# The plan and the eight gated experts, interleaved in periods of seven steps

**Profile.** The page is one execution under the profiler, slowest core; times in us unless marked ns, Lnnn a source line. Parts: engine busy times, 40 slices in busy tenths (PEclk is TensorE's granted clock), DMA queues, the critical chain, the costliest instruction groups (busy, mean ns, idle before and its releaser), DMA issues. The chain is left out here.

```text
span 325.7 us, 4440 instructions; the slowest of 8 cores (319.3 to 325.7 us)
## 1 busy us (share of the span) xinstructions
PE 274.4 (84%) x1488; PEld 180.4 (55%) x1488; DVE 221.3 (68%) x619; ACT 120.5 (37%) x224; POOL 75.3 (23%) x96
## 2 busy tenths in 40 slices
PE   8969989999968497888799999787987998979760
PEld 3535978987744354454456764353645645445350
DVE  3886552999975988989868654593996664006571
ACT  2671154545314124344463224211104466733410
POOL 3450061636500840000000000038443310110211
PEclk9999987999979779999999999899999999999995
DMA  6888899000000000000000000017867300000001
GB/s 181 224 246 196 183 318 336 28 1 2 0 1 2 0 0 1 0 2 0 0 0 1 0 2 1 0 31 165 193 149 160 85 4 0 2 3 0 0 2 39
DMA packets 15692, 20.83 MB, mean 64 GB/s; under 512 B 3600, under 2 KB 9888, under 8 KB 15664
## 3 DMA queue, kind: packets, MB, share of 16 engines
q1 hardware_dynamic: 14880, 19.37, 22.5%
q10 hardware_dynamic: 784, 1.11, 1.6%
HBM read 13.86 MB, written 0.26 MB: 43 GB/s over the span
## 5 line engine op out<-in xcount | busy, mean ns | idle before, releaser
L90 PE MATMUL bank<-ballast 128*128 128x512 bf16 x215 | 53.0, 395 | 4.8 <-DVE own_la_latent_peak L1371 1.8
L843 PE MATMUL bank<-XT_high,own_w_high 128*128 128x512 f32 x64 | 36.4, 568 | 3.2 <-PEq L161 3.2
L90 PEld LDWEIGHTS bank<-ballast 128*128 128x128 bf16 x215 | 21.2, 103 | 28.7 <-issue 8.6
L906 ACT ACTIVATE own_ffn_silu<-bank 128x512 f32<-128x512 f32 x32 | 18.7, 597 | 46.5 <-PE bank L843 46.4
L853 PE MATMUL bank<-own_ffn_product,own_w_raw 128*128 128x512 f32 x64 | 34.7, 630 | 0.2 <-ACT Z L900 0.2
L1371 DVE TENSOR_REDUCE own_la_latent_peak<-bank 128x1 f32<-128x512 f32 (+3 forms) x44 | 26.8, 638 | 11.4 <-PE bank L1216 11.1
L967 DVE TENSOR_TENSOR own_ffn_product<-own_ffn_silu,bank 128x512 f32<-128x512 f32 x32 | 21.7, 682 | 11.4 <-DVE XB L954 5.7
L1330 ACT ACTIVATE own_la_prob<-bank 128x512 f32<-128x512 f32 (+1 forms) x44 | 23.0, 559 | 16.5 <-PE bank L1240 11.0
L843 PE MATMUL bank<-XT_low,own_w_high 128*128 128x512 f32 x64 | 26.1, 409 | 0.0
L843 PE MATMUL bank<-XT_high,own_w_low 128*128 128x512 f32 x64 | 26.0, 406 | 0.0
L1132 POOL TENSOR_TENSOR own_la_parts<-own_la_kr,own_la_parts 128x512 fp32r<-128x512 f32 x2 | 2.6, 1281 | 100.4 <-ACT own_la_parts L1343 100.4
(11 more groups left out here) (323 smaller groups left out, 572.6 us busy)
## 6 DMA issues: line engine op xcount, KB each, us to landing
own_w_raw<-in_ffn_w SPq DMA_DIRECT2D x8, 768.0 KB, 14.1
own_la_stack<-own_la_parts SPq DMA_DIRECT2D x20, 128.0 KB, 2.6
own_la_stack<-Z SPq DMA_DIRECT2D x20, 128.0 KB, 2.5
X<-in_x SPq DMA_DIRECT2D x8, 256.0 KB, 7.0
w_wk<-in_wk SPq DMA_DIRECT2D x1, 512.0 KB, 6.5
w_wqT<-in_wqT SPq DMA_DIRECT2D x1, 512.0 KB, 6.2
w_wv<-in_wv SPq DMA_DIRECT2D x1, 512.0 KB, 6.7
w_wo<-in_wo SPq DMA_DIRECT2D x1, 512.0 KB, 6.6
```

The costliest lines, as they stand in the source:

```text
L90: self.nc.tensor.matmul(bank[:, :], self.ballast[:, 0:P], self.ballast[:, :], start=True, stop=True)
L843: last = nc.tensor.matmul(o[:, :], matrix[of_weight][:, e, c * P:(c + 1) * P], p.XT_parts[of_token][:, :], start=(i == 0), stop=(i == len( ...
L906: a(silu[n % 2][:, :], bank[n % PAIRS_UP * 2][:, :], ACT.Silu).then_inc(S["silued"], 1)
```

**Starting point.**

| quantity | value |
|---|---|
| median of 3 runs | 331.24 us (329.23 to 337.29) |
| the profiled execution's own time | 327.67 us |
| its span on the slowest core (core 0) | 325.7 us |
| spans of the eight cores | 319.3 to 325.7 us |
| mean granted TensorE clock of the cores | 0.958 to 0.984 |
| PE busy over the span | 274.4 us (84%) |
| DVE busy over the span | 221.3 us (68%) |
| ACT busy over the span | 120.5 us (37%) |
| first product of `gated_experts` starts | 105.01 us |
| last product starts | 198.10 us |
| last `mix` starts | 202.75 us |

**Task.**

```python
la = -(xf @ gate_W.T) / 0.05
for _ in range(20):
    la = la - logsumexp(la, axis=-1, keepdims=True)
    la = la - logsumexp(la, axis=-2, keepdims=True)
pi = exp(la)
_, top_idx = top_k(pi, 2)
g = einsum('nd,efd->enf', xf, W_gate)        # 8 experts, 512 hidden each
u = einsum('nd,efd->enf', xf, W_up)
y = einsum('enf,edf->end', silu(g) * u, W_down)
for k in range(2):
    out = out + y[top_idx[:, k], arange(N)] * pi[:, k:k + 1]
```

**Patch.** The Sinkhorn iterations stand before the products of steps 0 and 2 to 5, 8 to 12, 15 to 19 and 22 to 25 (five steps with an iteration in seven), and each one's column total is placed two or three steps later on TensorE, behind the gate, the up or the down matmuls of that step (`TOTALED_AT`). The logarithms of a span are taken on ScalarE at steps 7, 14, 21 and 27, and VectorE takes them into `la` before the products of the same steps. Gate and up have banks of their own, two and three, and are signalled apart; there are three silu buffers, five product buffers, and the down matmuls follow four steps behind. The down matmul has the product tile as the stationary operand and the weights as the moving one, four matmuls of 128 columns for one of 512, so that the output comes with tokens on partitions and the transposes go. exp(la) is written a second time with experts outside (`eT`), and the row scaling writes `scaledT` from it, so that the column sum reads neighbouring elements. The weights of the mix are found at steps 27 to 29, and experts 0 and 1 are added at step 30, experts 2 to 6 at step 31, and expert 7 straight from PSUM at the end.

```diff
@@ -48,9 +48,9 @@
 ROWS = 3 * L1 + 2
 SPLIT = (("high", "high"), ("high", "low"), ("low", "high"))
 VW = 32
-MIX_STEP = 23
 UP_EARLY = FC
-FIRST_STEP, PACE = 0, (1, 1)
+PERIOD = 7
+TOTALED_AT = ((2, "gate"), (2, "up"), (2, "up"), (2, "down"), (3, "gate"))
 SPLIT_EARLY = B
 
 
...
@@ -665,11 +665,12 @@
         sb = lambda name, shape: p.sb(f"plan_{name}", shape, ctx=self.ctx)
         shape = [P, NT, E0]
         self.e, self.scaled = sb("e", shape), sb("scaled", shape)
+        self.eT, self.scaledT = sb("eT", [P, E0, NT]), sb("scaledT", [P, E0, NT])
         self.row, self.row_log, self.row_scale = (sb(k, [P, NT]) for k in ("row", "row_log", "row_scale"))
         self.col, self.col_max, self.col_log, self.col_scale = (sb(k, [P, E0]) for k in ("col", "col_max", "col_log", "col_scale"))
         self.total = p.bank[7][:, 64:64 + E0]
         self.S = {k: p.sem(f"plan_{k}") for k in ("row_shifted", "row_exped", "row_summed", "row_logged", "col_peaked", "col_maxed", "col_shifted",
-                                                  "col_exped", "col_summed", "col_totaled", "col_logged", "dve", "closed", "logged", "absorbed", "opened")}
+                                                  "col_exped", "col_summed", "col_totaled", "col_logged", "dve", "closed", "logged", "absorbed", "opened", "turned")}
         self.by_row = lambda x: x[:, :].unsqueeze(2).to_broadcast(shape)
         self.by_col = lambda x: x[:, :].unsqueeze(1).to_broadcast(shape)
         self.columns = lambda x: x[:].rearrange("p t e -> p e t")
@@ -677,6 +678,14 @@
         ends = np.cumsum(self.SPANS)
         self.span_end = {int(n) - 1: i for i, n in enumerate(ends)}
         self.span_start = {int(n) - s: i for i, (n, s) in enumerate(zip(ends, self.SPANS))}
+        self.step_of, self.total_at, self.absorb_at, self.log_at = [], {}, {}, {}
+        for span, n in enumerate(self.SPANS):
+            for k in range(n):
+                self.step_of.append(span * PERIOD + 1 + k if self.step_of else 0)
+                later, behind = TOTALED_AT[k]
+                self.total_at.setdefault((self.step_of[-1] + later, behind), []).append(len(self.step_of) - 1)
+            self.absorb_at[self.step_of[-1] + 2] = span
+            self.log_at[(span + 1) * PERIOD - (span == len(self.SPANS) - 1)] = span
 
...
         act.wait_ge(self.S["absorbed"], span + 1)
         self.nc.scalar.activation(self.e[:], self.p.la[:], ACT.Exp).then_inc(self.S["opened"], 1)
+        if span < len(self.SPANS):
+            self.nc.scalar.activation(self.eT[:], self.columns(self.p.la), ACT.Exp).then_inc(self.S["turned"], 1)
...
         c.link(v.reciprocal(self.row_scale[:, :], self.row[:, :]))
-        c.link(v.tensor_tensor(scaled[:], plan[:], self.by_row(self.row_scale), ALU.mult))
-        v.tensor_reduce(self.col[:, :], self.columns(scaled), AX, ALU.add).then_inc(S["col_summed"], 1)
+        if i in self.span_start:
+            dve.wait_ge(S["turned"], self.span_start[i] + 1)
+        c.link(v.tensor_tensor(self.scaledT[:], self.eT[:], self.row_scale[:, :].unsqueeze(1).to_broadcast([P, E0, NT]), ALU.mult))
+        v.tensor_reduce(self.col[:, :], self.scaledT[:], AX, ALU.add).then_inc(S["col_summed"], 1)
...
-    STEPS, RING, LAG, PAIRS_UP, Y = E0 * FC, 4, 3, 3, 6
-    silu, product = [sb(f"silu{i}", [P, T]) for i in range(2)], [sb(f"product{i}", [P, T]) for i in range(RING)]
-    yT, xn = p.Z[:].rearrange("p n d -> p (n d)").rearrange("p (e t) -> p e t", e=E0), p.x4
+    STEPS, SILUS, PRODUCTS, LAG, TAKE_LATER = E0 * FC, 3, 5, 4, 8
+    GATE, UP, Y, TURN = (0, 1), (2, 3, 4), (5, 6), 0
+    silu, product = [sb(f"silu{i}", [P, T]) for i in range(SILUS)], [sb(f"product{i}", [P, T]) for i in range(PRODUCTS)]
...
-    hooks = {}
-    if plan:
-        for i in range(plan.iterations):
-            hooks.setdefault(min(FIRST_STEP + i * PACE[0] // PACE[1], STEPS - 1), []).append(i)
-    TURN = 7
-
-    mix_at = {}
-    for i in range(E0):
-        mix_at.setdefault(max(MIX_STEP + i, (i + 1) * FC + LAG), []).append(i)
+    sums_at = {n: i for i, n in enumerate(plan.step_of)} if plan else {}
+    absorb_at, log_at, total_at = (plan.absorb_at, plan.log_at, plan.total_at) if plan else ({}, {}, {})
+    MIX_STEP = 27
+    MIXED_AT = {MIX_STEP + 3: (0, 1), MIX_STEP + 4: tuple(range(2, E0 - 1))}
 
...
-            def widen(n):
-
-                e, c, k = n // FC, n % FC, n % PAIRS_UP
-                if plan and c == 0:
-                    pe.wait_ge(p.w1_split, 2 * e + 2)
-                if n >= PAIRS_UP:
-                    pe.wait_ge(S["multiplied"], n - PAIRS_UP + 1)
-                for matrix, o in ((gate, bank[2 * k]), (up, bank[2 * k + 1])):
-                    for i, (of_weight, of_token) in enumerate(SPLIT):
-                        last = nc.tensor.matmul(o[:, :], matrix[of_weight][:, e, c * P:(c + 1) * P], p.XT_parts[of_token][:, :],
-                                                start=(i == 0), stop=(i == len(SPLIT) - 1))
-                last.then_inc(S["upped"], 1)
+            def three(o, matrix, n):
+
+                e, c = n // FC, n % FC
+                for i, (of_weight, of_token) in enumerate(SPLIT):
+                    last = nc.tensor.matmul(o[:, :], matrix[of_weight][:, e, c * P:(c + 1) * P], p.XT_parts[of_token][:, :],
+                                            start=(i == 0), stop=(i == len(SPLIT) - 1))
+                return last
+
+            def gate(n):
+
+                if plan and n % FC == 0:
+                    pe.wait_ge(p.w1_split, n // FC * 2 + 1)
+                if n >= len(GATE):
+                    pe.wait_ge(S["silued"], n - len(GATE) + 1)
+                three(bank[GATE[n % len(GATE)]], of_gate, n).then_inc(S["gated"], 1)
+
+            def up(n):
+
+                if plan and n % FC == 0:
+                    pe.wait_ge(p.w1_split, n // FC * 2 + 2)
+                if n >= len(UP):
+                    pe.wait_ge(S["multiplied"], n - len(UP) + 1)
+                three(bank[UP[n % len(UP)]], of_up, n).then_inc(S["upped"], 1)
 
             def narrow(n):
 
                 e, c = n // FC, n % FC
+                o = bank[Y[e % len(Y)]]
                 pe.wait_ge(S["multiplied"], n + 1)
-                if c == 0 and e:
-                    pe.wait_ge(S["y_taken"], e)
-                nc.tensor.matmul(bank[Y][:, :], down[:, e, c, :], product[n % RING][:, :], start=(c == 0), stop=(c == FC - 1)).then_inc(S["narrowed"], 1)
-
-            def turn(e):
-
-                pe.wait_ge(S["y_taken"], e + 1)
-                if e:
-                    pe.wait_ge(S["mixed"], e)
-                elif plan:
-                    pe.wait_ge(plan.S["logged"], len(plan.SPANS))
+                if c == 0 and e >= len(Y):
+                    pe.wait_ge(S["y_taken"], e - len(Y) + 1)
                 for t in range(TT):
-                    last = nc.tensor.transpose(bank[TURN][:, t * P:(t + 1) * P], yT[:, e, t * P:(t + 1) * P], p.ident[:, :])
-                last.then_inc(S["y_turned"], 1)
+                    of_tile = slice(t * P, (t + 1) * P)
+                    last = nc.tensor.matmul(o[:, of_tile], product[n % PRODUCTS][:, of_tile], down[:, e, c, :], start=(c == 0 and t == 0),
+                                            stop=(c == FC - 1 and t == TT - 1))
+                last.then_inc(S["narrowed"], 1)
+
+            def totals(n, behind):
+
+                for i in total_at.get((n, behind), ()):
+                    plan.pe_total(pe, plan.GUARDED + i)
 
             for n in range(STEPS):
-                widen(n)
-                if plan and n == 1:
-                    p.keep_running(bank[Y], 16)
-                for i in range(plan.GUARDED if plan and n == 1 else 0):
-                    plan.pe_total(pe, i)
-                    p.keep_running(bank[Y], 10)
-                for i in hooks.get(n - 1, ()):
-                    plan.pe_total(pe, plan.GUARDED + i)
+                if plan and n == 2:
+                    p.keep_running(bank[Y[0]], 16)
+                    for i in range(plan.GUARDED):
+                        plan.pe_total(pe, i)
+                    p.keep_running(bank[Y[0]], 14)
+                gate(n)
+                totals(n, "gate")
+                up(n)
+                totals(n, "up")
                 if n >= LAG:
                     narrow(n - LAG)
-                for e in mix_at.get(n, ()):
-                    turn(e)
-            for i in hooks.get(STEPS - 1, ()):
-                plan.pe_total(pe, plan.GUARDED + i)
+                totals(n, "down")
             for n in range(STEPS - LAG, STEPS):
                 narrow(n)
-            for e in sum((es for n, es in mix_at.items() if n >= STEPS), []):
-                turn(e)
-            p.keep_running(bank[0], 20)
+            p.keep_running(bank[1], 20)
             pe.wait_ge(S["normed"], 1)
...
-                a(yT[:, e, :], bank[Y][:, :], ACT.Copy).then_inc(S["y_taken"], 1)
```

(110 more changed lines are left out.)

**Estimate beforehand.** VectorE was taken to bound the expert stage while the plan is worked; with 19 iterations over 28 steps TensorE would, at 17.5 us per seven steps. The stage's mix ends 14 us earlier, nothing behind changes: 316 us, range 309 to 323.

**After the run.** Faster: a run takes 4.1% less time than it did.

| | before | after |
|---|---|---|
| median time | 332.31 us (4 runs, 329.23 to 337.29) | 318.04 us (4 runs, 315.54 to 318.53) |
| ratio | | 0.9585, 95% interval 0.9488 to 0.9683 |
| time of the profiled execution | 327.67 us | 317.84 us |
| span of the slowest core | 325.7 us | 316.2 us |
| PE, DVE, ACT busy on it | 274.4, 221.3, 120.5 us | 271.8, 216.9, 122.1 us |

The kernel became faster, by about 4%.

A forecast was written before the change was run, and what follows sets the result against it.

The forecast's parts named there:

- a stage that ends 14 us earlier: Expert stage: its mix ends near 190 instead of 203.9, 14 us less.
- VectorE bounds the steps with the plan, TensorE the others: Expert stage before: 19 steps go by VectorE's pace, 3.13 us with an iteration; 13 by TensorE's, 2.25 us each.
- After the change TensorE bounds the period, at 17.5 us: Seven steps with five iterations: TensorE needs 17.5 us, VectorE some 16.5 us.
- The first product stays where it was: Start of the expert stage: VectorE's first product stays near 105.0.
- The sum over neighbours saves 0.2 us: Each iteration on VectorE: about 0.2 us less for the column sum that reads neighbours.
- Behind the last product six mixes and some waits, 7.5 us: Stage end: last product near 182.5, then six mixes of 1.12 us and some waits, ending near 190.
- Nothing behind the stage changes: The part of the kernel behind the stage's mix: no change in time.
- The rival: TensorE stopped at totals in every step, 337 us: Totals ahead of VectorE stop TensorE's queue; all 32 steps take 3.13 us, about 337 us; chance of slower 0.04.

**Why the prediction was right.**

It forecast 316 us from a stage that ends 14 us earlier (the stage runs from VectorE's first reduction of the plan to the first layer norm statistic behind the last mix); the kernel took 318.04 us, and the stage became 13.5 us shorter. That the time came so close is in part luck. The 14 us taken off the median of 331.24 us give 317.2, and nothing says where the rest of the forecast comes from. And the medians fell by 14.3 us, though stage and what follows it explain 11.8: beside the kernels of the experiments the kernel before had medians of 330.35 and 329.23 us, not 332.31.

The main cause is TensorE's lead over the Sinkhorn sums. Before, VectorE did an iteration before each of the first 19 products, and TensorE stood in its queue at each column total: 3.13 us for a step whose matmuls take 2.25. Now five iterations are spread over seven steps, and their totals stand two or three steps later in TensorE's queue. So TensorE goes on with later steps while VectorE sums, up to three steps ahead, and in the two free steps VectorE draws level. TensorE is busy for 17.7 of the 18.05 us of such a period of seven steps. With the totals put one step behind, and all else as in the new kernel, the stage was 9.2 us longer and the time 327.57 us. With the spreading alone in the old order it was 3.6 us longer than before the change, and with tokens on partitions alone 3.3 us shorter. So the lead needs late totals, and what it brings beside the spreading is shown; late totals without the spreading, or with the banks and buffers of before, were not run.

Point by point:

- *VectorE bounds the steps with the plan, TensorE the others.* Right: tokens on partitions alone did not move the steps with the plan, and cut those with a mix from 2.69 to 2.28 us.
- *After the change TensorE bounds the period, at 17.5 us.* The engine was right; the period is 18.05. The down matmul in four cost no more than forecast (0.80 to 0.89 us a step; before it was 0.86, a step of 2.24 us less six matmuls of 0.23), and a total between running matmuls mostly 0.14 us, not 0.24. Undersized was what remains of waiting, for which the forecast had no term: at a span's end two exponentials and a table load on ScalarE (2.35 us) hold up the Silu that frees a bank, and TensorE stands for 0.5 us; one total in a period still comes 0.3 us ahead of its sum. VectorE, forecast at 16.5 us a period, is busy for 15.5 and waits up to 0.5 us for a total.
- *The first product stays where it was.* It came 0.6 us later after the plan's start (12.0 instead of 11.4 us on core 0), for the second exponential stands ahead of the first Silu; without that exponential it was back at 11.4, as a mean over the cores.
- *The sum over neighbours saves 0.2 us.* It does, 0.42 against 0.62 us, but VectorE no longer sets the pace: with one layout the kernel took 317.86 us, the period 18.0 and the stage 0.7 us less. This part of the change brings nothing.
- *Behind the last product six mixes and some waits, 7.5 us.* They take 7.96 us (184.19 to 192.15), and the stage on core 0 is 96.4 us long, as the forecast's end at 190 says too (190 less the plan's start at 93.6). Misses cancelled there: counted from the plan's start, the product of step 27 came 0.6 us late, the last four steps took 8.5 instead of 9.5 us, and the row of mixes 0.5 us more than forecast.
- *Nothing behind the stage changes.* This is the step that failed. That part took 1.7 us more. TensorE's ballast, matmuls that only keep it busy, starts behind the last down matmul and now ends 0.7 us ahead of the last mix; before, it ran on for 3.1 us behind it. So TensorE is idle for 4.47 us instead of 0.70, and the granted clock of the 12 us behind is 0.65, against 0.97 before. A ballast of 36 matmuls instead of 20 brought the clock there to 0.90 but not the time back: on five of eight cores instead of one the clock fell later, behind another wait. Why on these, the runs do not show. Cores with a clock of 1.00 in the 60 us behind the stage took 120.3 to 121.0 us for this part before the change and with the longer ballast alike; the new kernel has no such core.
- *The rival: TensorE stopped at totals in every step, 337 us.* It did not happen, but its mechanism is real. Totals one step behind gave iteration steps of 2.93 us; the cost was 9 us, because two steps in seven stayed free, while in the rival all 32 steps pay.

**What to carry to other kernels.**

Where a slow chain on one engine needs a small result from a busy one, place that small instruction in the busy engine's queue where its operand is surely ready. The place in the queue was worth more here than any work saved: 9.2 us of the stage, against 3.3 for the tokens on partitions. The engine also needs buffers to run ahead; how many, no run here shows. Then look which engine is busy for the whole period: work taken off the other one (here the second layout) brings nothing, and what it adds at a span's end is on the path. Work put off to the end of a stage also leaves another engine idle there, and the rows behind it have to be counted too.

**What the runs showed of the hardware that was not expected.**

- A total of two records takes 0.14 us between running matmuls (131.60 to 131.74) and 0.25 us after a wait (134.18 to 134.43 before the change).
- Four multiply-adds of a mix took 1.12 us from PSUM and 1.13 us from SBUF (with tokens on partitions alone): the source made no difference.
- TensorE's granted clock was still 1.00 from 192.15 to 196 us, while it had next to no work for 4.47 us; then it was 0.50, its lower level of 1.2 GHz, for 6 us (196 to 202 us on core 0), of which TensorE worked for 4.3, and full again from 203 us on. The Trainium skill, page "TensorE: Matmul & The Clock Gate", section "What's actually happening", says that the default state is throttled and activity releases it; the trace agrees: the clock fell behind the idle time and rose while TensorE was at work.
- The same wait of TensorE need not have the same effect on all cores: with the longer ballast, 1.84 us without work were followed by a granted clock of 0.57 over 4 us on core 4, and 1.85 us at the same place in the kernel by 1.00 on core 0. Of the kernel before, too, the two cores that had 0.96 in the 48 us that begin 12 us behind the stage took 123.1 and 123.9 us behind the stage, the others 120.4 to 121.8.
